# Last turn of a four-layer cross-attention kernel: its last two layer norms and the store, one sequence at a time

**Profiler page.** One profiled execution on the slowest core, in us unless ns is written; L12 is line 12 of the kernel. 1 busy time (PEld: TensorE's weight loads), 2 busy tenths in 40 slices (PEclk: granted clock), 3 DMA queues, 4 the chain that ended last, 5 costly groups with the idle time before them and its releaser, 6 DMA issues.

```text
span 654.5 us, 13834 instructions
## 1 busy us (share of the span) xinstructions
PE 597.4 (91%) x5474; PEld 474.3 (72%) x5474; DVE 404.1 (62%) x1023; ACT 357.1 (55%) x720; POOL 178.4 (27%) x182
## 2 busy tenths in 40 slices
PE   3898899999999999999999999999999999997853
PEld 3766686779686887779686977778686977676543
DVE  2494567476866677476856677586756676562421
ACT  2543366366636667366736666376636665467232
POOL 4030114023150405123241406023331407023032
PEclk9999899999999999999999999999999999999577
DMA  7400000000000000100010000100010000000000
GB/s 219 80 1 18 2 9 1 18 3 1 2 25 18 1 2 1 41 3 1 1 41 3 1 2 1 43 1 1 2 42 3 1 2 12 7 2 2 1 17 16
DMA packets 18624, 10.48 MB, mean 16 GB/s; under 512 B 3328, under 2 KB 17920, under 8 KB 18560
## 3 DMA queue, kind: packets, MB, share of 16 engines
q1 hardware_dynamic: 18560, 9.58, 5.4%
HBM read 7.48 MB, written 2.10 MB: 15 GB/s over the span
## 4 chain that ended last, share of the span: by engine, by line
PE 84%; DVE 5%; ACT 5%; issue 2%; POOL 1%; DMA 1%; POOLq 0%; DVEq 0%; SPq 0%; ACTq 0%
PE ps_big L1165 14%; PE ps_small L1206 8%; PE ps_small L1305 6%; PE ps_big L1238 5%; PE ps_big L1256 5%; PE ps_big L1149 4%; PE ps_big L1197 4%; PE ps_big L1132 4%; PE ps_small L1023 4%; PE ps_big L1305 3%; PE ps_big L1271 3%; PE ps_big L1185 2%; PE ps_small L1271 2%; PE ps_small L1214 1%; ACT probT L586 1%
## 5 line engine op out<-in xcount | busy, mean ns | idle before, releaser
L783 DVE TENSOR_REDUCE nmax<-ps_big 128x16 f32<-128x1024 f32 x96 | 114.6, 1222 | 88.1 <-PE ps_big L1238 67.7
L586 ACT ACTIVATE probT<-ps_big 128x1024 f32<-128x1024 f32 x64 | 62.1, 1021 | 88.3 <-PE ps_big L1260 88.3
L497 POOL TENSOR_TENSOR early<-early,rsum 128x1024 f32<-128x1024 f32 x16 | 44.1, 2754 | 160.6 <-DVE rsum L815 160.6
L597 ACT ACTIVATE hT<-ps_big,cols 128x256 f32<-128x256 f32 x128 | 49.4, 483 | 16.3 <-PE ps_big L1165 16.3
L504 POOL TENSOR_TENSOR rstd<-var,half_power 128x4 f32<-128x4 f32 x24 | 24.4, 1016 | 110.7 <-DVE var L837 110.7
L1206 PE MATMUL ps_small<-fold_v,probT 128*128 128x128 f32 x448 | 53.0, 277 | 0.0
L614 ACT ACTIVATE pre<-pre,shift,rstd 128x128 f32<-128x128 f32 x96 | 39.5, 484 | 24.7 <-POOL shift L505 24.7
L1206 PEld LDWEIGHTS ps_small<-fold_v,probT 128*128 128x128 f32 x448 | 51.1, 192 | 2.3 <-issue 2.3
L493 POOL TENSOR_TENSOR rs<-ms,half_power 128x4 f32<-128x4 f32 x8 | 8.1, 1018 | 143.0 <-DVE ms L762 143.0
L1165 PE MATMUL ps_big<-y_hi,up_hi 128*128 128x256 f32 x128 | 39.1, 306 | 1.7 <-DVEq L861 1.7
L814 DVE TENSOR_REDUCE sums<-early 128x16 f32<-128x1024 f32 x32 | 38.0, 1187 | 1.1 <-DVE x L869 1.1
(11 more groups left out here) (259 smaller groups left out, 1403.3 us busy)
## 6 DMA issues: line engine op xcount, KB each, us to landing
x_in<-x SPq DMA_DIRECT2D x8, 256.0 KB, 2.7
out<-pre SPq DMA_DIRECT2D x8, 256.0 KB, 2.4
early<-L_xattn_wk SPq DMA_DIRECT2D x1, 512.0 KB, 3.7
early<-L_xattn_wq SPq DMA_DIRECT2D x1, 512.0 KB, 4.6
early<-L_xattn_wv SPq DMA_DIRECT2D x1, 512.0 KB, 6.9
early<-L_xattn_wo SPq DMA_DIRECT2D x1, 512.0 KB, 8.3
c_in<-ctx SPq DMA_DIRECT2D x8, 64.0 KB, 2.2
m_in<-mask_Bx1x1xS_if SPq DMA_DIRECT2D x8, 64.0 KB, 3.2
```

Source lines behind the costliest of these rows:

```text
L497: pool.tensor_tensor(out=prob[:, g, 1, :].rearrange("p (h k) -> p h k", k=KL), in0=prob[:, g, 1, :].rearrange("p (h k) -> p h k", k=KL), i ...
L586: act.activation(probT[l][:, g, 4 * half:4 * half + 4, :], psum[b.region][:, :].rearrange("p (c q) -> p c q", q=QL), ACT.Exp, scale=scale) ...
L597: last = act.activation(hT[:, g, c, :], psum[b.region][:, c * QL:(c + 1) * QL], ACT.Gelu if l == "1" else ACT.Relu, bias=col(("b1_c%d" if ...
L783: return dve.tensor_reduce(out=nmax[l][:, g, part * HEADS:(part + 1) * HEADS], in_=ps[:, :].rearrange("p (h k) -> p h k", k=KL), op=ALU.ma ...
```

**Old kernel.**

- time, median of 3: 656.07 us
- the profiled execution's own time, its span: 656.31 us, 654.5 us
- granted TensorE clock, mean of the span: 0.973
- TensorE matmul busy: 597.4 us, 91%
- VectorE busy: 404.1 us, 62%
- ScalarE busy: 357.1 us, 55%
- GpSimd busy: 178.4 us, 27%
- q1 (loads and stores): 9.58 MB, 5.4% of 16 engines

**Computes.**

```python
def layernorm(x, g, b):
    mu = jnp.mean(x, axis=-1, keepdims=True)
    var = jnp.mean((x - mu) ** 2, axis=-1, keepdims=True)
    return (x - mu) * jax.lax.rsqrt(var + EPS) * g + b
...
attn = jax.nn.softmax(scores / jnp.sqrt(jnp.float32(EMBED)), axis=-1)
out = jnp.einsum('bhqk,bkhd->bqhd', attn, v).reshape(B, S, E)
attention = out @ w_out + b_out
x = layernorm(attention + query, g1, beta1)                       # "stats3", "norm3"
ff = jax.nn.relu(x @ w_ff1 + b_ff1) @ w_ff2 + b_ff2               # "h3", "f3"
return layernorm(ff + x, g2, beta2)                               # "stats4", "norm4"
```

**Change tried.** In the last turn the statistics, the power, the normalisation and the factor and offset of the first norm are done for each sequence by itself, on the same engines as before. Those of the second norm are done for each sequence too; there VectorE also normalises (one tensor-scalar a tile) and applies factor and offset (two operations on the two tiles), in place of ScalarE and GpSimd. Each sequence is stored by a DMA of its own. The other seven turns keep their stages. The semaphores that were raised once in the last turn are raised twice.

```diff
     "last": {
@@
-        "vector": ("y1T_1 stats4- f1_0 f1_1 s2_0 s2_1 rsum2 o2_0 o2_1 s3_0 s3_1 max3_1 at3_0 at3_1 w3_0 w3_1 stats3 y3T_0 y3T_1 "
-                   "f3_0 f3_1 stats4"),
+        "vector": ("y1T_1 stats4- f1_0 f1_1 s2_0 s2_1 rsum2 o2_0 o2_1 s3_0 s3_1 max3_1 at3_0 at3_1 w3_0 stats3_0 w3_1 stats3_1 y3T_0 y3T_1 "
+                   "f3_0 stats4_0 f3_1 stats4_1 norm4_0 norm4_1"),
         "scalar": ("y1T_1 h1_0 h1_1 x2T_0 norm4- x2T_1 s2_0 s2_1 p2T_0 p2T_1 q3T_0 q3T_1 max3_0 st3_00 st3_01 st3_10 st3_11 pv3_0 "
-                   "pv3_1 a3T_0 a3T_1 norm3 y3T_0 y3T_1 h3_0 h3_1 norm4"),
-        "gpsimd": ("stats4- x3_bias stats3 norm4- norm3 stats4 norm4"),
+                   "pv3_1 a3T_0 a3T_1 norm3_0 norm3_1 y3T_0 y3T_1 h3_0 h3_1"),
+        "gpsimd": ("stats4- x3_bias stats3_0 stats3_1 norm4- norm3_0 norm3_1 stats4_0 stats4_1"),
@@
-            store(TURNS - 1)
-            sp.wait_ge(stored, 16 * TURNS + 16)
+            for g in SEQS:
+                sp.wait_ge(out_ready, TURNS + g)
+                sp.dma_start(out.rearrange("(i g) (t p) d -> i g p t d", g=G, p=P)[TURNS - 1, g, :, :, :], pre["4"][:, g, :, :]).then_inc(stored, 16)
+            sp.wait_ge(stored, 16 * (TURNS + G))
@@
-                def power(l, i):
-                    pool.wait_ge(var_ready[l], i + 1)
-                    link(pool.tensor_tensor(out=rstd[l][:, :], in0=var[l][:, :], in1=half_power[:, :], op=ALU.pow))
-                    pool.tensor_tensor(out=shift[l][:, :], in0=shift[l][:, :], in1=rstd[l][:, :], op=ALU.mult).then_inc(rstd_ready[l], 1)
+                def power(l, count, first, last):
+                    c = slice(first * TILES, (last + 1) * TILES)
+                    pool.wait_ge(var_ready[l], count)
+                    link(pool.tensor_tensor(out=rstd[l][:, c], in0=var[l][:, c], in1=half_power[:, c], op=ALU.pow))
+                    pool.tensor_tensor(out=shift[l][:, c], in0=shift[l][:, c], in1=rstd[l][:, c], op=ALU.mult).then_inc(rstd_ready[l], 1)
@@
+                def gain_of_one(g):
+
+                    pool.wait_ge(z_ready["3"], turn + 1 + g)
+                    dst, src = (b[:, g * TILES:(g + 1) * TILES, :] for b in (y_bias["3"], z["3"]))
+                    link(pool.tensor_tensor(out=dst, in0=src, in1=row("g1").unsqueeze(1).broadcast_to([P, TILES, D]), op=ALU.mult))
+                    pool.tensor_tensor(out=dst, in0=dst, in1=row("beta1").unsqueeze(1).broadcast_to([P, TILES, D]),
+                                       op=ALU.add).then_inc(y_bias_ready["3"], 1)
@@
-                def norm(l, i):
-                    act.wait_ge(rstd_ready[l], i + 1)
-                    for n in range(G * TILES):
+                def norm(l, count, first, last):
+                    act.wait_ge(rstd_ready[l], count)
+                    for n in range(first * TILES, (last + 1) * TILES):
                         src = pre[l][:, n // TILES, n % TILES, :]
                         last = act.activation(src, src, ACT.Identity, bias=shift[l][:, n:n + 1], scale=rstd[l][:, n:n + 1])
                     last.then_inc(z_ready[l], 1)
@@
-                def statistics(l):
-
-                    for n in range(G * TILES):
+                def statistics(l, first=0, last_one=G - 1):
+
+                    tiles = range(first * TILES, (last_one + 1) * TILES)
+                    c = slice(first * TILES, (last_one + 1) * TILES)
+                    for n in tiles:
                         last = dve.bn_stats(stats[l][:, n, :], pre[l][:, n // TILES, n % TILES, :])
                     link(last)
                     dve.sem_inc(stats_written, 1)
-                    for n in range(G * TILES):
+                    for n in tiles:
                         last = dve.bn_aggr(mv[l][:, n, :], stats[l][:, n, :])
                     link(last)
-                    dve.tensor_scalar(shift[l][:, :], mv[l][:, :, 0], -1.0, None, ALU.mult)
-                    dve.tensor_scalar(var[l][:, :], mv[l][:, :, 1], LN_EPS, None, ALU.add).then_inc(var_ready[l], 1)
+                    dve.tensor_scalar(shift[l][:, c], mv[l][:, c, 0], -1.0, None, ALU.mult)
+                    dve.tensor_scalar(var[l][:, c], mv[l][:, c, 1], LN_EPS, None, ALU.add).then_inc(var_ready[l], 1)
+
+                def last_norm(g):
+
+                    dve.wait_ge(rstd_ready["4"], turn + 1 + g)
+                    for n in range(g * TILES, (g + 1) * TILES):
+                        last = dve.tensor_scalar(z["4"][:, n, :], z["4"][:, n, :], rstd["4"][:, n:n + 1], shift["4"][:, n:n + 1],
+                                                 ALU.mult, ALU.add)
+                    link(last)
+                    dst = z["4"][:, g * TILES:(g + 1) * TILES, :]
+                    link(dve.tensor_tensor(out=dst, in0=dst, in1=row("g2").unsqueeze(1).broadcast_to([P, TILES, D]), op=ALU.mult))
+                    dve.tensor_tensor(out=dst, in0=dst, in1=row("beta2").unsqueeze(1).broadcast_to([P, TILES, D]),
+                                      op=ALU.add).then_inc(out_ready, 1)
@@
                 def feed_forward_out(l, g):
-                    dve.wait_ge(y_bias_ready[l], turn + 1)
+                    dve.wait_ge(y_bias_ready[l], turn + 1 + (g if l == "3" and turn == TURNS - 1 else 0))
@@
                 def y_T(l, i, g):
-                    pe.wait_ge(z_ready[l], i + 1)
+                    pe.wait_ge(z_ready[l], i + 1 + (g if l == "3" and turn == TURNS - 1 else 0))
```

More of the change, by code:

```diff
@@ L522, in stages @@
                         **of_each("sums0", normalise), "x3_bias": x3_and_bias,
-                        "stats1": lambda: power("1", turn), "stats3": lambda: power("3", turn), "stats4": lambda: power("4", turn),
+                        "stats1": lambda: power("1", turn + 1, 0, G - 1), "stats3": lambda: power("3", turn + 1, 0, G - 1), "stats4": lambda: power("4", turn + 1, 0, G - 1),
+                        **of_each("stats3", lambda g: power("3", turn + 1 + g, g, g)), **of_each("stats4", lambda g: power("4", turn + 1 + g, g, g)),
+                        **of_each("norm3", gain_of_one),
                         "norm1": lambda: gain("1", turn, "ln_g", "ln_b", y_bias["1"][:, :, :], y_bias_ready["1"]),
@@ L640, in stages @@
                     named[name] = lambda key=key, dst=dst: drain(key, dst, lambda ps: ps[:, :].rearrange("p (c n) -> p c n", n=P))
-                named.update({"norm1": lambda: norm("1", turn), "norm3": lambda: norm("3", turn), "norm4": lambda: norm("4", turn)})
+                named.update({"norm" + l: (lambda l=l: norm(l, turn + 1, 0, G - 1)) for l in "134"})
+                named.update(of_each("norm3", lambda g: norm("3", turn + 1 + g, g, g)))
                 for l, scale in (("1", SCALE1), ("3", SCALE3)):
@@ L954, in stages @@
                          **of_each("o2", output2), **of_each("w3", out3),
-                         "stats1": lambda: statistics("1"), "stats3": lambda: statistics("3"), "stats4": lambda: statistics("4")}
+                         "stats1": lambda: statistics("1"), "stats3": lambda: statistics("3"), "stats4": lambda: statistics("4"),
+                         **of_each("stats3", lambda g: statistics("3", g, g)), **of_each("stats4", lambda g: statistics("4", g, g)),
+                         **of_each("norm4", last_norm)}
                 for l in "13":
```

**Predicted.** After the last turn's last big product, one latency chain with no engine full was taken to bound the kernel. First norm 1.35, second norm 3.35 and store 0.2 sum to 4.9 us off 656.07: 651.1 us, range 649.5 to 652.8.

**Outcome.** Change in run time: -0.89%.

The kernel after takes 651.77 us (median of 6 runs, 650.36 to 654.03) against 657.25 us before (6 runs, 656.01 to 659.62); the medians lie 5.5 us apart. The ratio is put at 0.9911, 95% interval 0.9888 to 0.9933, which is 5.9 us less (4.4 to 7.4). 651.1 us and a gain of 4.9 us were forecast, counted from the 656.07 us of the first three runs of before.

What follows compares the result with a forecast made beforehand.

Steps and rivals of the forecast that it cites:

- step on the second norm: Last turn's second norm: sequence 0 done by about 647.0, sequence 1 1.45 us later, at 648.45 not 651.83; gain 3.35 us.
- step on the first norm: Last turn's first norm: split by sequence, the copy feeding the hidden product starts near 632.6, not 633.94; gain 1.35 us.
- step on the store: Kernel's end, after the last store's issue: half the bytes start with the second sequence; gain 0.2 us.
- step on the clock: Hidden product: TensorE still falls to 1.2 GHz before the transposes, and the rise moves with the product; no gain counted.
- heaviest loss that the prediction feared: Kernel's end: 1.2 GHz through both down products, some 3.4 us, and small stores queueing about 2 us, giving 656.5 us.

**Why the prediction was right, and where three of its steps were off.**

The prediction read the end of the last turn as one chain of waits in which no engine is full, gave the first norm 1.35 us, the second 3.35 us and the store 0.2 us, and forecast 651.1 us. The kernel came to 651.77 us, from 657.25 us in the same runs. That the times agree so well is in part luck: the forecast was counted from a median of three runs, 656.07 us, and six runs put the kernel before 1.2 us higher, while the gain was larger than forecast too. The chain was read rightly but for its middle: in the hidden and the down product (9.04 us up to the addition of sequence 1) TensorE is full, and there the change gained nothing.

The steps are judged here in one profiled execution each, from the first reciprocal of the last attention on VectorE, the last point that the change cannot have moved. From this mark to the end before took 30.19 us and after 24.82.

The main cause is the second norm: from the addition of sequence 1 to the issue of the last store before took 7.90 us and after 4.50, and with this norm and the store changed alone it was 4.50 too. This is 3.40 of the 5.37 us that the end of the kernel became shorter. It needs both halves of the change. With the norm on VectorE but still on both sequences at once the stretch was 6.14 us, because VectorE sat idle for 1.42 us until GpSimd had the power ready. With the split, but normalised on ScalarE and with factor and offset on GpSimd as before, it was 5.65 us, because GpSimd had to raise the power of sequence 1 and then run four operations of 0.72 us in a row. With both, VectorE never waits behind the addition: it works on sequence 0 while GpSimd raises the power of sequence 1. One gain is 1.76 us alone, the other 2.25, both together 3.40; they overlap by 0.6 us.

The step on the second norm held: it put VectorE's finish of sequence 0 some 3.1 us behind the addition and sequence 1 at 1.45 us more; they were 3.04 and 1.46 us. Inside the 1.45 us two errors cancelled, which is luck: the two tensor-scalars were put at 0.2 us each and took 0.60 together, while the gaps between the operations came to almost nothing. The step also named the right engine. The power of sequence 1 was ready 0.26 us before VectorE was free for it, so that a faster power would change nothing here. With the 1.31 us that the forecast gave to power and shift, where 1.00 were measured, it would have been 0.05 us too late.

The step on the first norm was right in mechanism and 0.42 us too small: from the mark to the first matmul of the hidden product before took 10.58 us and after 8.81, so 1.77 us instead of 1.35, and it was the same 8.81 to 8.82 us in all five kernels with this split. The main mis-sized term is power and shift on GpSimd. It was kept at 1.31 us, but with two columns instead of four the power takes 0.70 us, and from its start to that of the activations 1.01 us went by instead of 1.34. The addition of sequence 1 came 0.75 us later (0.8 forecast) and the time from it to the power was 0.53 us shorter (0.4 forecast for the statistics). There is also a slip in the sum. With the power starting at 630.18 before, 0.8 us later, 0.4 us shorter and 1.31 us kept, sequence 1 leaves the power near 631.9, not near 631.7 as stated. So the terms carry a gain of about 1.15 us, they fell short by 0.6, and the slip made the miss look smaller.

The step on the store was half its size. It put 0.2 us on halving the last DMA, without a row that priced a smaller one. From the issue of the last store to the end it took 2.67 us with 256 KB and 2.24 with 128 KB; with the norms split and one store alone put back it took 2.68 us. The Trainium skill, on the page "SBUF — State Buffer", section "The DMA setup-cost knee", gives a transfer about 2 us that do not depend on its size, plus bytes over 436 GB/s, by which half of 256 KB would save an estimated 0.3 us. The runs agree that most of the time is fixed, and the measured 0.43 us decides on the slope.

The step on the clock missed in both its parts in the profiled execution of after. It said that TensorE would fall to 1.2 GHz before the transposes. The transposes of sequence 0 still ran at 2.4 GHz (0.44 us for two, 0.69 for the next two), and the clock fell between the two pairs. It also expected the rise to come as much earlier as the hidden product. Before, the rise came 4.5 us after the first hidden matmul; after, 5.3, so that all of the product but its last matmul ran at 1.2 GHz and the stretch to the second addition became 0.23 us longer. The traces show why it came late: the clock fell only 7.3 us behind the mark, against 4.8 in before, and then stayed at 1.2 GHz for 6.8 us, against 10.2. A late fall is not peculiar to the new first norm. Of all eight executions, three had it at 7.3 to 7.4 us: after, the kernel with one store, and the one with only the second norm and the store changed. In just these three the clock had come up late ahead of the mark, at 623.2 us or later, where the other five had it up by 620.4. In the other three with the new first norm it fell ahead of the transposes, as forecast, and the rise came 2.7 to 3.4 us after the product's start.

Whether the earlier product has a hand in the rise stays open. The clock was down for 6.8 us in all five executions with the new first norm, and with the old one for 10.2 us twice and 6.8 once. A cost of the earlier product is not shown: the stretch took 8.53 to 9.21 us with the old first norm and 8.46 to 9.27 with the new one. The heaviest loss that the prediction feared, the clock at 1.2 GHz through both down products and the two small stores queueing behind each other, did not come. The clock was up at 640.3 us, as the first down product began, and the last store, issued 1.44 us behind the other, was over 2.24 us later.

The errors of 0.42 us (first norm), 0.23 (store) and 0.05 (second norm) in one direction and 0.23 us (clock) in the other leave 5.37 us in the profiled pair against 4.9 forecast. The gain in whole times, 5.9 us by the ratio with an interval of 4.4 to 7.4, agrees with both.

**What to carry to other kernels.**

At the end of a kernel, where each engine waits for the next, split the last stage by independent halves and check for the second half which engine it will queue at: here splitting gained 2.25 us while GpSimd did the elementwise work and 3.40 us once VectorE did, since only then GpSimd's power for the one half ran under VectorE's work on the other and nothing queued behind it. Price small operations at their new size, from two sizes of the same operation if the trace has them.

To judge a change of the last few microseconds by one profile each, measure from the last instruction that the change cannot have moved. The eight profiled executions came to that mark up to 6.3 us apart, while most stretches behind it repeated to a few hundredths.

**What the runs showed of the hardware.**

- The power on GpSimd takes 0.70 us on two columns and 1.02 us on four: about 0.4 us fixed and 0.16 us a column, worked out from these two.
- Elementwise operations with two inputs, on 256 and 512 columns: 0.43 and 0.69 us on VectorE, 0.72 and 1.26 on GpSimd, so 1.7 to 1.8 times as long. The Trainium skill, "Trainium Architecture — The Big Picture", section "The five engines, in one table", has GpSimd twice as slow as VectorE at streaming elementwise work, which these rows bear out roughly at this small size. The row of GpSimd with 512 columns, in the kernel before:

```profile
649.20 1.26 POOL L513 TENSOR_TENSOR pre<-pre,bc 128x512 f32<-128x512 f32 x1 [1.76 <-ACT pre L614]
```

- The same instructions brought the eight executions to the first reciprocal of the last attention, the mark, between 624.0 and 630.3 us. In the latest of them, with only the second norm and the store changed, the granted clock was 0.90 over the first 50 us where before had 1.00, and the addition that ends the second layer of the last turn began at 604.63 instead of 599.78 us; in the one with a single store, that addition was at 603.59 us, with a clock of 1.00 over the first 50 us and 0.97 over the next 50, as in before, so there the clock of these stretches does not explain it and the cause stays open. From that addition to the mark it took 23.6 to 26.2 us, 24.53 in before and 26.17 in after, whose clock was down earlier and up later.
